# Holding back the last stores of a count stage, and moving the first row exchange to ScalarE's queue, in a graph network kernel

## The diff under test

The loop over the tiles leaves the last five matrix stores and the last two stores of degrees undone, and the sync engine issues them at the start of the attention stage, behind the loads of `wfc` and of the first head of `x`. ScalarE widens the tiles in another order: 6 to 9, then the first row's copy, store and reload, which it issues from its own queue, then 0 to 2 behind the wait for tile 8's stores, then 3 to 5 behind that for tile 9's. The slots of `y` are numbered anew to fit that order. The first head's spread row goes to another place in PSUM. The degrees (`deg`, `inv`, the largest one) are read back and worked on in the last head's steps, not between the maxima of the second. In the count stage VectorE computes the ranges of the windows halfway through the making of `oh_rem`, not after it.

```diff
@@ count_matrices, sync
-            def tile(tt, b, more=True):
+            def tile(tt, b, more=True, kept=0):
...
-                tile_staged(sp, tt, b)
-                for r in range(R):
+                if kept < R:
+                    tile_staged(sp, tt, b)
+                for r in range(R - kept):
                     sp.dma_start(dram["ct"][r]..., stage[0:T, b, r]).then_inc(stored[b], 16)
-                sp.dma_start(dram["deg"]...).then_inc(stored[b], 16)
+                if not kept:
+                    sp.dma_start(dram["deg"]...).then_inc(stored[b], 16)
...
-            tile(NT // 2 - 1, 0)
-            tile(NT // 2 - 1, 1, False)
+            tile(NT // 2 - 1, 0, kept=2)
+            tile(NT // 2 - 1, 1, more=False, kept=3)
@@ count_matrices, vector
             for i in range(0, NRUN, REM_R):
                 nc.vector.tensor_tensor(oh_rem[:, i:i + REM_R, 0:T, :], ...)
-            dve.wait_ge(row_in, 32)
...
-                                           op0=ALU.mult, op1=ALU.add).then_inc(rng_ready, 1)
+                if i == NRUN // 2:
+                    ranges()
             dve.wait_ge(tab_in, 16)
@@ attention
+Y_AT = [(u + 3) % YS for u in range(NU)]
+WIDENED = [6, 7, 8, 9, 0, 1, 2, 3, 4, 5]
@@ attention, sync
             load_x(0)
-            for b in range(2):
-                sp.wait_ge(stored[b], 16 * (R + 1) * (NT // 2))
-            sp.wait_ge(proj_out, 16 * NT)
-            sp.dma_start(part, dram["deg"]...).then_inc(deg_in, 16)
+            for b, kept in ((0, 2), (1, 3)):
+                g = NT - 2 + b
+                for r in range(R - kept, R):
+                    sp.dma_start(dram["ct"][r]..., stage[0:T, b, r]).then_inc(stored[b], 16)
+                sp.dma_start(dram["deg"][g:g + 1, :], ...).then_inc(stored[b], 16)
...
             load_x(1)
-            spread_low(0)
-            sp.wait_ge(inv_ready, 1)
-            for t in range(NT):
-                sp.dma_start(dram["inv"]...).then_inc(inv_out, 16)
             spread_low(1)
+            sp.wait_ge(proj_out, 16 * NT)
...
             sp.wait_ge(maxed, NU)
+            for b in range(2):
+                sp.wait_ge(stored[b], 16 * (R + 1) * (NT // 2))
+            sp.dma_start(part, dram["deg"]...).then_inc(deg_in, 16)
...
@@ attention, scalar
+            def first_low():
+                act.wait_ge(low_kept, 1)
+                act.dma_start(dram["low"][0]..., row[:]).then_inc(low_out, 16)
+                act.wait_ge(low_out, 16)
+                act.dma_start(a_rows[rows_of(0), :], dram["low"][0, 0:2]).then_inc(r1_in[0], 16)
+                act.dma_start(lowb[:, 0], dram["low"][0, 2:3].to_broadcast([T, N])).then_inc(low_in[0], 16)
-            for b in range(2):
-                act.wait_ge(stored[b], 16 * (R + 1) * (NT // 2))
             act.wait_ge(proj_out, 16 * NT)
-            for t in range(NT):
+            for t in WIDENED:
+                if t == 0:
+                    keep_low(0)
+                    first_low()
+                    act.wait_ge(stored[0], 16 * (R + 1) * (NT // 2))
+                if t == 3:
+                    act.wait_ge(stored[1], 16 * (R + 1) * (NT // 2))
                 nc.scalar.copy(csum[:, t], csum16[:, t]).then_inc(widened, 1)
-            keep_low(0)
             keep_low(1)
             bend(0)
@@ attention, vector
                 if t == NT // 2:
-                    degrees()
+                    weight_turned()
...
+                    if h == H - 1 and s == 3:
+                        degrees()
@@ attention, vector and tensor
-                if u == 0:
-                    dve.wait_ge(widened, NT)
+                if u < YS:
+                    dve.wait_ge(widened, 2 * u + 2)
...
-                nc.vector.tensor_tensor_reduce(junk[:, u % 2], a1[:, 0:N], nbr[:, t], ...)
+                nc.vector.tensor_tensor_reduce(junk[:, u % 2], a1 if h else r1, nbr[:, t], ...)
...
             def spread(h):
-                if h:
+                to = a1 if h else r1
+                if h >= 2:
                     pe.wait_ge(maxed, h * NT)
```

More of the change, by code:

```diff
@@ L174, in tile @@
                     sp.dma_start(a_rows[m * H:(m + 1) * H, bass.ds(g * T, T)], splitrow[:, m]).then_inc(rows_out, 16)
-                tile_staged(sp, tt, b)
-                for r in range(R):
+                if kept < R:
+                    tile_staged(sp, tt, b)
+                for r in range(R - kept):
                     sp.dma_start(dram["ct"][r].rearrange("(s p) (u c d) -> p s u c d", p=T, c=2, d=T)[:, :, bass.ds(tt, 1), b].rearrange(
                         "p s u d -> p s (u d)"), stage[0:T, b, r]).then_inc(stored[b], 16)
-                sp.dma_start(dram["deg"][bass.ds(g, 1), :],
-                             stage[T:T + 1, b].rearrange("a r s d -> a (r s d)")).then_inc(stored[b], 16)
+                if not kept:
+                    sp.dma_start(dram["deg"][bass.ds(g, 1), :],
+                                 stage[T:T + 1, b].rearrange("a r s d -> a (r s d)")).then_inc(stored[b], 16)
             with sp.Fori(0, NT // 2 - 1) as tt:
@@ L254, in _, with ranges @@
             dve.wait_ge(consts, 10)
+            def ranges():
+                dve.wait_ge(row_in, 32)
+                dve.wait_ge(consts, 10)
+                for m, op in enumerate((ALU.min, ALU.max)):
+                    nc.vector.tensor_reduce(rowp[:, m], row[:, m].rearrange("w (i c) -> w i c", c=CG), AX.X,
+                                            op).then_inc(dv, 1)
+                dve.wait_ge(dv, 2)
+                nc.vector.tensor_scalar(hit[:, 0], rowp[:, 0], wst[:, 1:2], None, ALU.is_le).then_inc(dv, 1)
+                dve.wait_ge(dv, 3)
+                nc.vector.scalar_tensor_tensor(out=hit[:, 0], in0=rowp[:, 1], scalar=wst[:, 0:1], in1=hit[:, 0],
+                                               op0=ALU.is_ge, op1=ALU.mult).then_inc(dv, 1)
+                dve.wait_ge(dv, 4)
+                for m in range(2):
+                    nc.vector.tensor_tensor(hit[:, 1 + m], hit[:, 0], num[:, m], ALU.mult).then_inc(dv, 1)
+                dve.wait_ge(dv, 6)
+                for m in range(2):
+                    nc.vector.tensor_reduce(rng[:, 2 + m:3 + m], hit[:, 1 + m], AX.X, ALU.max).then_inc(dv, 1)
+                dve.wait_ge(dv, 8)
+                nc.vector.tensor_scalar(rng[:, 1:2], rng[:, 2:3], 1.0, None, ALU.max).then_inc(dv, 1)
+                nc.vector.tensor_scalar(rng[:, 0:1], rng[:, 3:4], -1.0, float(NRUN), ALU.mult, ALU.add).then_inc(dv, 1)
+                dve.wait_ge(dv, 10)
+                nc.vector.scalar_tensor_tensor(out=rng[:, 0:1], in0=rng[:, 1:2], scalar=-1.0, in1=rng[:, 0:1],
+                                               op0=ALU.add, op1=ALU.min).then_inc(dv, 1)
+                dve.wait_ge(dv, 11)
+                nc.vector.scalar_tensor_tensor(out=rng[:, 2:3], in0=rng[:, 0:1], scalar=128.0, in1=rng[:, 1:2],
+                                               op0=ALU.mult, op1=ALU.add).then_inc(rng_ready, 1)
             for i in range(0, NRUN, REM_R):
@@ L568, with attention @@
 R1_SPANS = [(286, 512), (798, N - 798), (0, 286)]
-def attention(nc, io, dram, x, res, share, oT, cols, csum, csum16, nbr, y, stored, proj_out, rows_out, node, ident):
+def attention(nc, io, dram, stage, x, res, share, oT, cols, csum, csum16, nbr, y, stored, proj_out, rows_out, node, ident):
     a1_high, a1_low, a2_col, a_rows = cols
@@ L595, in attention @@
         kinds_at = over[0:64, NT * 96:NT * 96 + N]
+        deg = over[0:NT * R, 2300:2300 + T]
+        top_row = over[0:1, 2430:2430 + NT * R]
         kind_col = sb("kind_col", [64, 1], F32)
-        part = pw[0:NT * R, 2].rearrange("q (s d) -> q s d", s=NT)
-        deg = pw[0:NT * R, 1, 0:T]
+        part = junk[0:NT * R].rearrange("q b n -> q (b n)").bitcast(F32).rearrange("q (s d) -> q s d", s=NT)
         top_col = sb("top_col", [NT * R, 1], F32)
@@ L616, in attention @@
         dc = sem("dv_c0"); inv_ready = sem("inv_ready"); inv_out = sem("inv_out"); deg_turned = sem("deg_turned")
-        most_in = sem("most_in"); nodes_read = sem("nodes_read")
+        most_in = sem("most_in"); top_in = sem("top_in"); nodes_read = sem("nodes_read")
         maxed = sem("maxed"); bias_step = sem("bias_step"); low_ready = sem("low_ready"); low_turned = sem("low_turned")
@@ L645, in _ @@
             load_x(0)
-            for b in range(2):
-                sp.wait_ge(stored[b], 16 * (R + 1) * (NT // 2))
-            sp.wait_ge(proj_out, 16 * NT)
-            sp.dma_start(part, dram["deg"].rearrange("t (r s d) -> (t r) s d", r=R, s=NT)).then_inc(deg_in, 16)
+            for b, kept in ((0, 2), (1, 3)):
+                g = NT - 2 + b
+                for r in range(R - kept, R):
+                    sp.dma_start(dram["ct"][r].rearrange("(s p) d -> p s d", p=T)[:, :, g * T:(g + 1) * T],
+                                 stage[0:T, b, r]).then_inc(stored[b], 16)
```

(69 more changed lines are left out.)

## The program it belongs to

```python
def gat(h, W_fc, attn_l, attn_r, W_res, src, dst):       # 1250 nodes, 40000 edges, 12 heads of 64
    hh = h.reshape(n, H, D)
    ft = einsum('nhd,ed->nhe', hh, W_fc)
    a1 = einsum('nhd,hd->nh', ft, attn_l); a2 = einsum('nhd,hd->nh', ft, attn_r)
    e = leaky_relu(a1[src] + a2[dst], 0.2)
    ee = exp(e - segment_max(e, dst)[dst])
    alpha = ee / segment_sum(ee, dst)[dst]
    agg = segment_sum(alpha[:, :, None] * ft[src], dst)
    return relu((einsum('nhd,ed->nhe', hh, W_res) + agg).reshape(n, H * D))
x = layernorm(x + gat(x, ...))
x = layernorm(x + rgcn3(x, node_type_3, (src, dst), edge_type_3, ...))  # three layers: mean over edges
                                                                        # of each of 3 types, times weights
```

## The kernel as it stood

| | before |
|---|---|
| median of 3 runs | 2454.03 us |
| profiled execution, its own time | 2453.71 us |
| its span | 2451.9 us |
| mean granted TensorE clock | 0.955 |
| PE busy | 2185.7 us (89%) |
| DVE busy | 1227.1 us (50%) |
| ACT busy | 785.2 us (32%) |
| POOL busy | 448.4 us (18%) |

### One profiled run, no edit

The page is one execution under the profiler, slowest core; times in us unless marked ns, Lnnn a source line. Parts: engine busy times, 40 slices in busy tenths (PEclk is TensorE's granted clock), DMA queues, the critical chain, the costliest instruction groups (busy, mean ns, idle before and its releaser), DMA issues.

```text
span 2451.9 us, 30026 instructions
## 1 busy us (share of the span) xinstructions
PE 2185.7 (89%) x10969; PEld 1837.1 (75%) x10970; DVE 1227.1 (50%) x1875; ACT 785.2 (32%) x1071; POOL 448.4 (18%) x369
## 2 busy tenths in 40 slices
PE   6998761888888489999999999999999899999997
PEld 2555540333333389999999899999999899999997
DVE  7887665999996542332332342332322343343335
ACT  1132332888888221121221331221211231212212
POOL 0000000899999200000000000000000000000000
PEclk8999895899999699999999999999999999999999
DMA  1133332211110343333433323333333413335332
GB/s 49 40 87 89 89 90 62 95 32 32 33 32 17 109 130 91 93 112 109 117 87 102 108 65 96 103 111 99 109 92 98 132 59 113 111 106 142 97 101 75
DMA packets 139169, 215.26 MB, mean 88 GB/s; under 512 B 87475, under 2 KB 87713, under 8 KB 139028
## 3 DMA queue, kind: packets, MB, share of 16 engines
q1 hardware_dynamic: 99921, 149.41, 21.3%
q0 software_dynamic: 38544, 62.32, 8.9%
q10 hardware_dynamic: 588, 1.92, 0.3%
HBM read 182.51 MB, written 30.70 MB: 87 GB/s over the span
## 4 chain that ended last, share of the span: by engine, by line
PE 58%; DMA 4%; DVE 3%; ACT 1%; issue 0%; ACTq 0%; DVEq 0%
PE banks L1160 30%; PE banks L1132 27%; DMA w_raw<-in_L_gnn_w_root_dram 4%; DVE w_lo L1380 1%; ACT w_hi L1262 1%; PE banks L1184 0%; PE banks L1171 0%; DVE norm_stats L1352 0%; DVE res L1348 0%; PE banks L1202 0%; DVE h_lo L1411 0%; ACT accT L1291 0%; DVE tail_stats L1431 0%; DVE back L1429 0%; ACT accT L1253 0%
## 5 line engine op out<-in xcount | busy, mean ns | idle before, releaser
L1132 PE MATMUL banks<-ct_in,h_hi 125*128 125x416 f32 (+1 forms) x1710 | 604.7, 354 | 0.6 <-ACT accT L1253 0.6
L1132 PE MATMUL banks<-ct_in,h_lo 125*128 125x416 f32 (+1 forms) x1710 | 603.5, 353 | 0.0
L1160 PE MATMUL banks<-g_hi,w_hi 128*128 128x416 f32 (+1 forms) x1440 | 516.5, 359 | 23.3 <-DVE g_lo L1402 23.3
L1160 PE MATMUL banks<-g_hi,w_lo 128*128 128x416 f32 (+1 forms) x1440 | 514.5, 357 | 0.0
L1160 PE MATMUL banks<-g_lo,w_hi 128*128 128x416 f32 (+1 forms) x1440 | 512.1, 356 | 0.0
L1380 DVE TENSOR_TENSOR w_lo<-w_raw,w_hi 128x768 fp32r<-128x768 f32 (+1 forms) x228 | 227.9, 1000 | 475.1 <-ACT w_hi L1262 475.1
L1262 ACT CAST w_hi<-w_raw 128x768 fp32r<-128x768 f32 (+1 forms) x228 | 198.0, 868 | 467.0 <-PE banks L1160 353.5
L1132 PEld LDWEIGHTS banks<-ct_in,h_lo 125*128 125x128 f32 x1710 | 323.8, 189 | 4.2
L1132 PEld LDWEIGHTS banks<-ct_in,h_hi 125*128 125x128 f32 x1710 | 322.4, 189 | 4.3 <-ACT accT L1253 0.8
L1278 ACT CAST g_hi<-gs 128x416 fp32r<-128x416 f32 (+3 forms) x180 | 97.4, 541 | 702.1 <-DVE gs L1390 702.1
L904 PE MATMUL head_sums<-pw,x 125*65 125x512 f32 x720 | 274.7, 529 | 47.9 <-POOL pw L710 33.3
(11 more groups left out here) (197 smaller groups left out, 1550.2 us busy)
## 6 DMA issues: line engine op xcount, KB each, us to landing
w_raw<-in_L_gnn_w_rel_dram SPq DMA_DIRECT2D x117, 384.0 KB, 3.1
ct_in<-s_ct POOLq DMA_DIRECT2D x18, 2031.2 KB, 27.9
w_raw<-in_L_gnn_w_rel_dram SPq DMA_DIRECT2D x54, 448.0 KB, 4.7
ct_in<-s_ct POOLq DMA_DIRECT2D x9, 2041.0 KB, 28.6
s_ct<-ct_stage SPq DMA_DIRECT2D x30, 610.4 KB
w_raw<-in_L_gnn_w_root_dram SPq DMA_DIRECT2D x39, 384.0 KB, 3.2
w_raw<-in_L_gnn_w_root_dram SPq DMA_DIRECT2D x18, 448.0 KB, 5.5
low_spread<-s_low SPq DMA_DIRECT2D x12, 610.4 KB
```

The source lines that it names most:

```text
L1132: ins = nc.tensor.matmul(pb[0:rows, PA, 0:s.w], a, b, start=j == 0, stop=j == len(pairs) - 1)
L1160: ins = nc.tensor.matmul(pb[:, m, 0:s.w], a, b, start=s.first and j == 0, stop=s.last and j == len(parts) - 1)
```

## Timing with the edit

About level: a run takes 0.23% less time than it did.

The changed kernel takes 2448.98 us (median of 10 runs, 2445.01 to 2454.55) beside 2455.23 us for the kernel before (10 runs): a ratio of 0.9977, with a 95% interval of 0.9967 to 0.9986. That is 5.6 us, with 3.4 to 8.1 us in the interval. The profiled execution took 2446.59 us, with a span of 2444.7 us, 7.2 us less than before.

What follows compares the result with a forecast made beforehand. The store queue was taken to bound the count stage's end, then the held stores, landing near 414 us, the first weights: 422 instead of 433.1 us. Of 11 us gain 10.5 was taken: 2443.5 us, range 2438.5 to 2449.

Steps and rivals of the forecast that it cites:

- The mechanism at the boundary: End of the count stage: attention block begins at about 371 us, maxima end near 400, held stores then set the first weights.
- the time at which the last held store lands: Start of the attention block: five matrix stores, degrees and `x` load from 369.6 us give a last landing near 414 us.
- The start: Barrier after the count stage: held stores start at 369.6 us, some 2 us sooner through the 2.00 us table wait saved.
- the rhythm of the stores: Count stage: the 2 us saved at the start may be lost in the store-bound tiles, so 10.5 us taken, not 11.
- the way to the other side: Held stores, sharing engines with ScalarE's row and `x` load, land at 428 us; about 2458 us; chance of slower 0.02.
- The 6.6 us: Sync engine's queue: time of each matrix store, from 19.80 us for three; five need 33 us.
- The 11 us set aside for the `x` load and the two rows of degrees: Held stretch on the sync engine's queue: 5 us for the degrees' rows and 6 us for the first `x` load.
- The way from the last landing to GpSimd's first weights: Head 0: ScalarE widens three tiles (3.4 us), copies the second row, then 3.8 us to GpSimd's start at 422 us.

## Review

### Why the gain was half of what was predicted

**The cause, in short.** The change gains 5.6 us by the ratio of the runs (2448.98 us), where 10.5 were forecast. The last of the five held stores lands at 421.4 us, so the first weights come 4.3 us sooner than before, and the first head then gives 3.0 us more. Of these 5.6 us the kernel has about 3.4 with no store held back at all (2450.29 us), and with the stores of the last tile alone held back it gains 19.4 us (2434.66 us).

**The mechanism at the boundary was right.** The prediction said that the attention block would begin near 371 us and not near 390, and that the stores held back would then set the first weights. The block begins at 372 us. When only the last tile's stores were held back, the wait for the last store fell from 20.6 to 0.7 us and the kernel took 2434.66 us instead of 2448.98. The last held store does set the pace.

**The step that failed is the size of one term, the time at which the last held store lands.** The prediction had the queue start at 369.6 us and the last landing near 414. It is 421.4 us. The 7.4 us have three parts:

- The start, 2.4 us. The block's first transfer is issued at 372.0 us, not at 369.6. The ranges of the windows are computed earlier, and VectorE's key one-hots do start 2.3 us sooner (42.8 against 45.1 us). The prediction feared that the rhythm of the stores would take this lead, but it was still 2.1 us in the last windows (TensorE ends a window at 357.8 us against 359.9). It was lost in the 12 us behind that: the stage ends at 371.7 us against 371.1 before. TensorE pauses 1.65 us before its next window, not 0.40. This pause is 1.5 to 1.7 us in all five profiles of kernels that hold back the stores of tile 8, and 0.4 to 0.6 us in the three of kernels that don't; what TensorE waits for there the profile does not show. Then the next eight window matmuls took 2.35 us instead of 1.48, and the last ten transposes 2.46 instead of 1.96, with the granted clock at 0.65 of full speed from 360 to 373 us (0.81 before). With nothing held back the stage's last computation ends 1.9 us sooner than before and the block begins 2.6 us sooner.
- ScalarE's spread load, 4.0 us. ScalarE's own queue reloads the first head's row, spread over 125 partitions, while the held stores run. The prediction took the two queues to be independent in its sum, and named their contention only as the way to the other side. They are not: with the load cut from 625 to 25 KB the stretch from the first transfer to the last landing shrank from 49.4 to 45.4 us. The Trainium skill, "DMA: Bandwidth & Descriptors", section "Queues, rings and completion order", says that each transfer engine takes turns between the queues it has work for, a packet at a time. If the turns are of about as many rows from each queue, one with rows of 500 bytes beside one with rows of 5,000 bytes gets the small share. The trace agrees with that in direction: the stores fell from 83 to about 22 GB/s while ScalarE's load ran. It counts 251 rows of the stores to 129 of the load in 6 us, so the turns are not one row for one row.
- The remaining 1.0 us is the net of errors that mostly cancelled, which is luck. A matrix store costs 7.5 us and not 6.6: 625,000 bytes (the page's 610.4 KB) at the steady 83 GB/s of the view below. That is 4.5 us more for five. The 6.6 us were the issue time of three stores on the sync engine, divided by three, which leaves out what is still queued when the last issue ends: in the kernel before, the last issue ends at 390.1 us and the last landing is at 396.4. The 11 us set aside for the `x` load and the two rows of degrees were too large, as 49.4 us less five stores and the 4.0 us above leave 7.9.

The transfers of the changed kernel from 377 to 391 us, in 40 slices:

```profile
GB/s 91 93 105 107 101 83 84 83 84 80 86 80 86 86 80 84 84 83 81 84 83 84 83 83 83 84 83 84 81 83 83 83 86 83 81 83 84 83 81 83
...
q1 hardware_dynamic: 2507, 1.19, 37.6%
```

**So the first weights came 4.3 us sooner and not 11.** The way from the last landing to GpSimd's first weights was forecast as 8 us and took 7.3.

**A gain was missed.** The prediction ended its sum at the first weights. In the kernel before, head 0 was bound by VectorE: its ten steps and ten maxima could start only at 426.6 us, and GpSimd needed 29.4 us from its first weights to the end of that head. In the changed kernel VectorE does three steps and a maximum while ScalarE waits for the stores, and the same piece takes 26.3 us. These 3.0 us make 7.4 us in all by the end of head 0.

**Most of the gain does not need the held stores.** The prediction put the whole gain down to them. With nothing held back and all else of the change in place the kernel takes 2450.29 us. That is 3.4 us under the kernel before by ratio (0.9986, with 1.0 to 5.9 us in the interval), and head 0 ends at 455.7 us against 455.0 us with the change and 462.4 us before it. There VectorE's chain of twenty maxima sets the first weights. It ends 7.3 us sooner than before (GpSimd takes up its result at 418.7 against 426.0 us), because it starts 2.6 us sooner, holds 3.9 us less between the maxima (the degrees and a small copy took 4.2 us there, and the copy of 0.36 us stays), and has a gap of 0.64 us and not 1.49 between the heads, as the first head's spread row lies elsewhere in PSUM. That split is read from the traces; no run moved the degrees, or the row in PSUM, alone.

**Holding back five stores is worth little, and three are worth much.** Five bring the maxima forward by 16 us more, but 48 us pass behind the barrier from the first held store's issue to the last landing (373.1 to 421.4 us), while the queue lies empty for 13 to 14 of the 20 us ahead of it. Over the kernel with nothing held back they gain 1.3 to 3.2 us by the times, whose intervals overlap, and 0.7 us by the end of head 0. With only the three stores of the last tile held back, tile 8's fill the empty stretch, the last landing is at 400.8 us, and the kernel takes 2434.66 us, 15 to 16 us less than with nothing held back. The five also need the row's exchange on ScalarE's queue: with it on the sync engine's queue, behind the held stores, the kernel took 2454.65 us, no better than before.

**What scatters the changed kernel's times** (2445 to 2454.5 us) is a head that takes 32 to 33 us instead of 30.4, one in one profile and three in another of the same kernel. In one such head the granted clock was 0.79 over 8 us and the gather (the six matmuls that sum the weighted rows) took 3.52 us, not 2.26. Over whole heads, each one above 32 us in the eight profiles of this case has a mean granted clock of 0.87 to 0.95. The profile before has none. Why they fall where they do was not found out, nor why the undisturbed heads take 30.37 us here and 30.64 before. The two nearly cancel in the first two profiles: from the end of head 0 to GpSimd's start on the last head's maxima the kernel before and the change take 276.7 us each.

### What to carry to other kernels

Holding stores back behind a barrier pays only for those that the queue could not have moved before it: count the time for which the queue would lie empty. Here the kernel gained 3 us with none held back, 19 us with three and 6 us with five. Price a queued store by its bytes over the steady rate of the queue, not by the time its issue takes. After a prologue has been shortened, ask which engine bounds the first round behind it, as a stall of one engine can hide work of another and give part of it back.

### What the runs showed of the hardware

- Two queues fed by different engines do not share the transfer engines evenly. Over 6 us ScalarE's load of 5,000-byte rows moved 0.62 MB, and the stores in 500-byte rows 0.13 MB instead of 0.50. The last store landed 4.0 us later for it.
- A small transfer on another queue passes a backlog, at a price. The 15 KB row took 5.0 us to land beside the stores (391.72 to 396.74 us), and 1.35 us with no stores under way (407.70 to 409.05 us in the run with nothing held back).
- Stores of 500-byte rows from one queue run at 80 to 86 GB/s, 83 in most slices, while the 16 transfer engines are busy for 37.6% of the time.
- A drop of TensorE's granted clock in a stage that GpSimd paces still costs time, through the gather that GpSimd waits for: 1.6 us in the stretch shown above, where the clock was 0.79 over 8 us.
